# The four stages behind the experts move into the experts' block and are rewritten

**Profile.** How to read it: one execution, slowest core, us unless ns; L and a number is a source line. 1 busy time by engine, 2 the same in 40 slices (tenths; PEclk the granted TensorE clock), 3 DMA queues, 4 the chain that set the end, 5 groups by cost and what they waited for, 6 DMA issues and landing times. The chain is left out here.

```text
span 210.6 us, 3707 instructions; the slowest of 8 cores (208.6 to 211.2 us)
## 1 busy us (share of the span) xinstructions
PE 183.7 (87%) x1277; PEld 144.9 (69%) x1277; DVE 101.1 (48%) x352; ACT 94.9 (45%) x239; POOL 78.4 (37%) x116
## 2 busy tenths in 40 slices
PE   7998999999969899778899999999997799569760
PEld 2754587778758688655788999999974468444430
DVE  0202488789951414314963656566582144431430
ACT  5134203387744326536775556555513259404600
POOL 0000446787998121200585966556570000000000
PEclk9999999999985555899999999999999878656855
DMA  5999999100000000009992000000000000000001
GB/s 94 278 285 243 300 270 270 57 3 2 5 0 3 0 0 5 0 12 301 295 327 114 2 3 0 2 3 0 0 3 0 0 2 0 5 0 0 0 3 31
DMA packets 6087, 15.36 MB, mean 73 GB/s; under 512 B 2656, under 2 KB 4080, under 8 KB 5552
## 3 DMA queue, kind: packets, MB, share of 16 engines
q1 hardware_dynamic: 5776, 15.01, 24.7%
q10 hardware_dynamic: 288, 0.07, 0.1%
HBM read 14.95 MB, written 0.13 MB: 72 GB/s over the span
## 5 line engine op out<-in xcount | busy, mean ns | idle before, releaser
L2459 ACT ACTIVATE own_SG<-own_g_ps 128x264 f32<-128x264 f32 x46 | 18.0, 390 | 19.6 <-PE own_g_ps L2374 19.6
L2467 POOL TENSOR_TENSOR own_eWL<-own_W_late,own_eWH 128x256 fp32r<-128x256 f32 x28 | 20.6, 734 | 12.9 <-ACT own_eWH L2450 12.9
L2575 DVE TENSOR_TENSOR own_TP<-own_SG,own_u_ps 128x264 f32<-128x264 f32 x34 | 14.6, 429 | 20.1 <-ACT own_SG L2459 20.1
L2113 PEld LDWEIGHTS own_qk_bank<-own_wU,own_wqk 128*128 128x128 f32 x96 | 17.4, 271 | 5.5 <-issue 4.9
L2372 PE MATMUL own_g_ps<-own_Hh,own_eWH 128*128 128x264 f32 x46 | 19.4, 422 | 1.7 <-ACT own_SG L2459 0.6
L2113 PE MATMUL own_qk_bank<-own_wU,own_wqk 128*128 128x128 f32 (+1 forms) x96 | 19.4, 357 | 0.5 <-PEq L1871 0.3
L2569 DVE TENSOR_TENSOR own_TP<-own_TP,own_rb_ps 128x264 f32<-128x264 f32 x44 | 17.6, 421 | 0.0
L2306 ACT ACTIVATE own_PR<-own_s_bank,own_NM 128x80 f32<-128x80 f32 x48 | 11.7, 326 | 12.4 <-DVE own_NM L2203 12.3
L2260 POOL TENSOR_TENSOR own_eWL<-own_eW,own_eWH 128x256 fp32r<-128x256 f32 x14 | 9.8, 723 | 17.5 <-ACT own_eWH L2320 17.5
L2608 PE MATMUL own_acc<-own_TP,own_W_late 128*128 128x264 f32 x56 | 15.4, 389 | 0.5 <-DVE own_TP L2569 0.5
L2234 POOL TENSOR_TENSOR own_S<-own_S,own_cs 128x256 f32<-128x256 f32 x16 | 13.6, 853 | 4.2 <-DVE own_S L2188 4.2
(11 more groups left out here) (261 smaller groups left out, 405.3 us busy)
## 6 DMA issues: line engine op xcount, KB each, us to landing
own_W_late<-in_wm SPq DMA_DIRECT2D x1, 3840.0 KB, 20.4
own_eW<-in_wm SPq DMA_DIRECT2D x2, 768.0 KB, 7.9
own_eW<-in_wm SPq DMA_DIRECT2D x1, 1536.0 KB, 14.3
own_W_late<-in_wm SPq DMA_DIRECT2D x1, 1536.0 KB, 8.5
own_wqk<-in_wqk SPq DMA_DIRECT2D x1, 1024.0 KB, 7.9
own_wc<-in_cws SPq DMA_DIRECT2D x1, 768.0 KB, 14.3
own_wv<-in_wv SPq DMA_DIRECT2D x1, 512.0 KB, 10.1
own_wo<-in_wo SPq DMA_DIRECT2D x1, 512.0 KB, 10.6
```

The costliest lines, as they stand in the source:

```text
L2113: mm = nc.tensor.matmul(qk_bank[:, i % 2, h, 0:width(n, i)], a.wqk[:, 2 * i + h, :], queries(n, w.U) if is_query(i) else tokens(n), start= ...
L2459: nc.scalar.activation(SG[:, c % SGS, :], g_ps[:, c % GATES, :], ACT.Silu).then_inc(s_silu, 1)
L2467: nc.gpsimd.tensor_tensor(e.WL[:, c % SPLIT_SLOTS, :, :], loaded(c, slice(0, 2)), e.WH[:, c % SPLIT_SLOTS, :, :], ALU.subtract).then_inc(e ...
L2575: nc.vector.tensor_tensor(TP[:, c % RING, :], SG[:, c % SGS, :], u_ps[:, c % UPS, :], ALU.mult).then_inc(s_late, 1)
```

**Old kernel.**

- time, three runs: 212.71, 214.53, 220.65 us (median 214.53)
- the profiled execution: 212.95 us
- its span, slowest core (core 6): 211.2 us
- spans of the other cores: 208.6 to 210.8 us
- PE / DVE / ACT / POOL busy, share of the span: 87% / 48% / 45% / 37%
- last product of the experts' stage is added to the stream: 160.61 to 161.10 us
- result's store is issued: 204.40 us

**Computes.**

```python
h = _layernorm(x, axis=-1) * (1 + ca) + sa
x = x + ga * attn(h)      # attn below
h = _layernorm(x, axis=-1) * (1 + cb) + sb
x = x + gb * ffn(h)       # ffn below
...
def _forward(x, ...):     # attn
    xn = _rmsnorm(x, norm_w)
    x_f, x_b = (xn[..., :D_HALF], xn[..., D_HALF:])
    out_f, out_b = _mamba2(x_f, ...), flip(_mamba2(flip(x_b), ...))
    return x + concatenate([out_f, out_b]) @ op_w.T + op_b
...
# _mamba2: causal convolution over 4 taps, silu, dt = softplus(...), state scan, + x * D,
#          times silu(z), rmsnorm with gnorm_w, @ outp_w.T
...
def _L1_ffn_ref(x, w_router, b_router, w1, b1, w2, b2):
    prob = softmax(x @ w_router + b_router)              # 16 blocks of 32
    mask = top 4 of prob
    h = relu(einsum('nd,ebd->neb', x, w1b) + b1b)
    return einsum('neb,ebd,ne->nd', h, w2b, mask) + b2
```

**Change tried.** All four stages are taken out of their own blocks and appended to the streams of the experts' block, where they use its PSUM banks (`g_ps`, `u_ps`, `rb_ps`, `acc`, `small_ps`). What they compute is arranged anew:

- The double norm: the mean square of the modulated output is worked out from three column products of the centred input (`z.squares`, `z.crossed`, a constant), so the second root starts before the modulated output `H` exists. The halo's mask is a factor in the matmul that spreads the second scale (`z.kept`) and no longer two multiplications of `U`.
- The mixer's output weights are multiplied ahead by the gate and by the centring (`z.GCI`, `OCG`, `ZW`), so the next norm's centred input comes straight out of the mixer's last matmuls into `d3`; the stream itself (`o_ps`, `XG`) is formed beside it. The mixer's jobs run in the order (3, 1, 2, 0) and not (1, 2, 0, 3).
- The router and the first FFN matmul take weights multiplied by the norm's scale (`z.wr`, `z.w1`), and the norm's shift goes into their biases. The router's logits are taken from the unscaled `D3`.
- The block mask becomes 0 or -1, times a selector of 3e38 in the same PSUM accumulation as the hidden layer, ahead of the relu, which ScalarE and VectorE share.
- Preparations run on GpSimd: one set at the start of the experts' block, used there by two small matmuls and one ScalarE copy, and one behind the last weight split.

The core of the diff (the four removed functions stand above):

```diff
+    def gpsimd_first(pool):
+        done = 0
...
+        nc.gpsimd.tensor_tensor(z.squares[:, 1:2], z.C1, z.C1, mul).then_inc(z.s_p, 1)
+        nc.gpsimd.tensor_tensor(z.crossed[:, :], z.C1, z.S1, mul).then_inc(z.s_p, 1)
...
+    def gpsimd_last(pool):
+        mul = ALU.mult
+        gate, centre, shape = z.G1.broadcast_to([P, P]), z.C2, [WT, WTILES, WT]
+        nc.gpsimd.tensor_tensor(z.GCI[:, 0, :], g.center[:, :], gate, mul)
+        nc.gpsimd.tensor_tensor(z.GCI[:, 1, :], g.ident[:, :], gate, mul).then_inc(z.s_pre, 1)
+        pool.wait_ge(m.s_load, 16 * m.loads)
+        nc.gpsimd.tensor_tensor(z.kept[:, :, :], g.ident[0:WT, 0:WT].unsqueeze(1).broadcast_to(shape),
+                                m.exists[0:WT, :].unsqueeze(2).broadcast_to(shape), mul).then_inc(z.s_kept, 1)
+        nc.gpsimd.tensor_tensor(z.gob[:, :], z.G1, g.vec["op_b"], mul)
+        nc.gpsimd.tensor_tensor(z.gb2[:, :], z.G2, g.vec["b2"], mul).then_inc(z.s_kept, 1)
+        pool.wait_ge(f.s_load, 16 * f.loads)
+        nc.gpsimd.tensor_tensor(z.wr[:, :], f.wr[:, :], centre.broadcast_to([P, BLOCKS16]), mul)
+        nc.gpsimd.tensor_tensor(z.w1[:, :], f.w1[:, :], centre.broadcast_to([P, HID1]), mul).then_inc(z.s_w1, 1)
...
+    def tensor(pe):
+        pe.wait_ge(z.s_columns, 2)
+        nc.tensor.matmul(z.fixed_ps[:, 0:1], g.center[:, :], z.crossed[:, :], start=True, stop=True)
+        nc.tensor.matmul(z.fixed_ps[:, 1:2], g.ones[:, :], z.meansq[:, :], start=True, stop=True).then_inc(z.s_fixed, 1)
...
+def window_tail(nc, g, w, m, f, z, banks, sb, sem, out):
...
+    def tensor(pe):
...
+        pe.wait_ge(s_x, 1)
+        nc.tensor.matmul(d2, g.center[:, :], w.X[:, :], start=True, stop=True).then_inc(s_d, 1)
+        for t in range(WTILES):
+            nc.tensor.matmul(ms2[:, t, 2:3], w.X[:, t * WT:(t + 1) * WT], z.fixed[:, 0:1], start=True, stop=True)
+        pe.wait_ge(s_sq, 1)
+        for t in range(WTILES):
+            mm = nc.tensor.matmul(ms2[:, t, 0:2], SQ2[:, t * WT:(t + 1) * WT], z.squares[:, :], start=True, stop=True)
+        mm.then_inc(s_ms, 1)
+        pe.wait_ge(z.s_pre, 1)
+        nc.tensor.matmul(ocg_ps, m.op[:, :], z.GCI[:, :, :].rearrange("o a b -> o (a b)"), start=True, stop=True).then_inc(s_ocg, 1)
+        pe.wait_ge(s_inv, 1)
+        for t in range(WTILES):
+            mm = nc.tensor.matmul(r1[:, t * WT:(t + 1) * WT], R1[:, t:t + 1].broadcast_to([WT, P]), g.ident[0:WT, 0:WT],
+                                  start=True, stop=True)
+        mm.then_inc(s_r, 1)
+        pe.wait_ge(s_ocgev, 1)
+        for dr in range(DIRS):
+            mm = scale_mixer_weights(dr)
+        mm.then_inc(s_z, 1)
+        fill(nc, g, idle, TAIL_FILL[0])
+        pe.wait_ge(z.s_kept, 1)
+        pe.wait_ge(s_inv, 2)
+        for t in range(WTILES):
+            mm = nc.tensor.matmul(r2[:, t * WT:(t + 1) * WT], R2[:, t:t + 1].broadcast_to([WT, P]), z.kept[:, t, :],
+                                  start=True, stop=True)
+        mm.then_inc(s_r, 1)
+        fill(nc, g, idle, TAIL_FILL[1])
+
+        pe.wait_ge(z.s_taps, TAPS)
...
+        for J, c in enumerate(JOBS):
+            if J == 1:
+                pe.wait_ge(s_zev, DIRS)
+            if J == 3:
+                pe.wait_ge(s_ev, DIRS)
...
+        pe.wait_ge(s_xb, 2)
+        nc.tensor.matmul(d3, g.center[:, :], XB[:, :], start=True, stop=False, skip_group_check=True)
...
+            mm = nc.tensor.matmul(d3, ZW[:, dr, 0, :], YN[:, dr, :], start=False, stop=(dr == DIRS - 1), skip_group_check=True)
+        mm.then_inc(s_d3, 1)
+        fill(nc, g, ups[:, 0, :], TAIL_FILL[2])
+        pe.wait_ge(s_sq3, 1)
...
+        pe.wait_ge(z.s_w1, 1)
+        pe.wait_ge(s_d3c, 1)
+        for t in range(TS):
+            mm = nc.tensor.matmul(lg[:, t, :], D3[:, t * P:(t + 1) * P], z.wr[:, :], start=True, stop=True)
+        mm.then_inc(s_lg, 1)
+        pe.wait_ge(s_r3, 1)
+        for t in range(TS):
+            mm = nc.tensor.matmul(r3[:, t * P:(t + 1) * P], R3[:, t:t + 1].broadcast_to([P, P]), g.ident[:, :],
+                                  start=True, stop=True)
+        mm.then_inc(s_rs3, 1)
+        for dr in range(DIRS):
+            mm = nc.tensor.matmul(o_ps, ZW[:, dr, 1, :], YN[:, dr, :], start=(dr == 0), stop=(dr == DIRS - 1))
+        mm.then_inc(s_o, 1)
+        pe.wait_ge(s_xn3, 1)
+        for c in range(CH):
+            nc.tensor.matmul(h_ps[c], z.w1[:, c * P:(c + 1) * P], XN3[:, :], start=True, stop=False, skip_group_check=True)
+        pe.wait_ge(s_mk, 1)
+        for t in range(TS):
+            mm = nc.tensor.transpose(mt_ps[:, t, :], MK[:, t, :], f.identb[:, :])
+        mm.then_inc(s_mt, 1)
+        pe.wait_ge(s_mev, 1)
+        for c in range(CH):
+            nc.tensor.matmul(h_ps[c], f.sel[:, c * P:(c + 1) * P], MKT[:, :, :].rearrange("e t k -> e (t k)"),
+                             start=False, stop=True, skip_group_check=True).then_inc(s_hw, 1)
+        for c in range(CH):
+            pe.wait_ge(s_hr[c % 2], c // 2 + 1)
+            mm = nc.tensor.matmul(y_ps, f.w2[:, c, :], HR[:, c, :], start=(c == 0), stop=(c == CH - 1))
+        mm.then_inc(s_y, 1)
+
+    def scalar(act):
...
+        nc.scalar.preload_act_table(ACT.Sqrt)
+        act.wait_ge(s_d, 1)
+        nc.scalar.activation(SQ2[:, :], d2, ACT.Square).then_inc(s_sq, 1)
+        act.wait_ge(s_ms, 1)
+        nc.scalar.activation(ST1[:, :], ms2[:, :, 0], ACT.Sqrt, bias=g.eps5[0:WT]).then_inc(s_root, 1)
+        act.wait_ge(s_ocg, 1)
+        nc.scalar.activation(OCG[:, :, :].rearrange("k a b -> k (a b)"), ocg_ps, ACT.Copy).then_inc(s_ocgev, 1)
+        act.wait_ge(s_t, 3)
+        nc.scalar.activation(ST2[:, :], T2[:, :], ACT.Sqrt, bias=z.fixed[0:WT, 1:2]).then_inc(s_root, 1)
+        nc.scalar.preload_act_table(ACT.Exp)
+        act.wait_ge(s_z, 1)
+        for dr, gain in enumerate((g.vec["gn_f"], g.vec["gn_b"])):
+            nc.scalar.activation(ZW[:, dr, :, :].rearrange("k a b -> k (a b)"), z_ps[dr], ACT.Identity, scale=gain).then_inc(s_zev, 1)
...
+        act.wait_ge(s_d3, 1)
+        nc.scalar.activation(SQ3[:, :], d3, ACT.Square).then_inc(s_sq3, 1)
+        act.wait_ge(s_ms3, 1)
+        nc.scalar.activation(ST3[:, :], ms3, ACT.Sqrt, bias=g.eps5).then_inc(s_st3, 1)
+        nc.scalar.preload_act_table(ACT.Exp)
+        act.wait_ge(s_l, 1)
+        nc.scalar.activation(V[:, :, :], V[:, :, :], ACT.Exp).then_inc(s_exp, 1)
+        act.wait_ge(s_mt, 1)
+        nc.scalar.activation(MKT[:, :, :], mt_ps, ACT.Copy).then_inc(s_mev, 1)
+        for c in range(0, CH, 2):
+            act.wait_ge(s_hw, c + 1)
+            act.wait_ge(s_bias, 2)
+            nc.scalar.activation(HR[:, c, :], h_ps[c], ACT.Relu, bias=b1[:, c:c + 1]).then_inc(s_hr[0], 1)
...
+    def vector(dve):
...
+        nc.vector.scalar_tensor_tensor(out=w.X[:, :], in0=acc[:, 0:WIN], scalar=g.mod[:, 0, 5, 0:1], in1=w.X[:, :],
+                                       op0=ALU.mult, op1=ALU.add).then_inc(s_x, 1)
+        dve.wait_ge(s_sq, 1)
+        nc.vector.tensor_copy(D[:, :], d2).then_inc(s_dc, 1)
+        dve.wait_ge(s_root, 1)
+        nc.vector.reciprocal(R1[:, :], ST1[:, :]).then_inc(s_inv, 1)
+        dve.wait_ge(s_inv, 1)
+        nc.vector.tensor_tensor(T2[:, :], R1[:, :], ms2[:, :, 1], ALU.mult).then_inc(s_t, 1)
+        dve.wait_ge(s_t, 1)
+        nc.vector.tensor_tensor(T2[:, :], T2[:, :], ms2[:, :, 2], ALU.add).then_inc(s_t, 1)
+        dve.wait_ge(s_t, 2)
+        nc.vector.tensor_tensor(T2[:, :], T2[:, :], R1[:, :], ALU.mult).then_inc(s_t, 1)
+        dve.wait_ge(s_dc, 1)
+        dve.wait_ge(s_r, 1)
+        nc.vector.scalar_tensor_tensor(out=Hd[:, :], in0=D[:, :], scalar=z.C1, in1=r1, op0=ALU.mult, op1=ALU.mult).then_inc(s_hd, 1)
+        dve.wait_ge(s_root, 2)
+        nc.vector.reciprocal(R2[:, :], ST2[:, :]).then_inc(s_inv, 1)
+        dve.wait_ge(s_hd, 1)
+        nc.vector.tensor_scalar(w.H[:, :], Hd[:, :], z.S1, None, ALU.add).then_inc(s_h, 1)
+        dve.wait_ge(s_h, 1)
+        dve.wait_ge(s_r, 2)
+        nc.vector.scalar_tensor_tensor(out=w.U[:, :], in0=w.H[:, :], scalar=g.vec["norm_w"], in1=r2,
+                                       op0=ALU.mult, op1=ALU.mult).then_inc(s_u, 1)
...
+        nc.vector.tensor_copy(D3[:, :], d3).then_inc(s_d3c, 1)
+        dve.wait_ge(s_st3, 1)
+        nc.vector.reciprocal(R3[:, :], ST3[:, :]).then_inc(s_r3, 1)
+        dve.wait_ge(s_r3, 1)
+        dve.wait_ge(s_lg, 1)
+        over = lambda t: t[:, :].unsqueeze(2).broadcast_to(blocks)
+        choose(nc.vector.tensor_tensor(V[:, :, :], lg, over(R3), ALU.mult))
+        dve.wait_ge(s_bias, 2)
+        choose(nc.vector.tensor_tensor(V[:, :, :], V[:, :, :], br[:, :].unsqueeze(1).broadcast_to(blocks), ALU.add))
...
+        nc.vector.tensor_tensor(V[:, :, :], V[:, :, :], over(MX), ALU.subtract).then_inc(s_l, 1)
+        dve.wait_ge(s_d3c, 1)
+        dve.wait_ge(s_rs3, 1)
+        nc.vector.tensor_tensor(XN3[:, :], D3[:, :], r3, ALU.mult).then_inc(s_xn3, 1)
...
```

(68 more changed lines are left out.)

537 lines of the change are left out of this document (253 added, 284 removed).

**After the run.** Run time went down by 4.0%.

The changed kernel takes 204.35 us (median of 4 runs, 203.89 to 205.37) against 213.75 us (median of 4, 212.71 to 220.65). The ratio of the comparable runs is 0.9596, 95% interval 0.953 to 0.9662: faster by 4.0%.

What follows compares the result with a forecast made beforehand. The last 43.3 us before the store were taken as bound by a cross-engine chain of waits, not engine busy time. Savings of 4.3 + 4.2 + 3.3 - 1.7 + 0.5 = 10.6 us from some 213 gave 202.5 us, range 199.5 to 206.

Steps and rivals of the forecast that it cites:

- The double norm: Between experts and mixer: three small VectorE operations replace the second pass, table load and mask go ahead, one border falls; 4.3 us saved.
- The mixer up to the third norm's square: Gate job ahead, output weights ready early, centring in the last matmuls, a border with its table load gone; 4.2 us saved.
- From that square to the router's exponential: Third norm's root to router's exponential: spreading, scaling, modulation and the border leave the router's chain; 3.3 us saved.
- the hidden layer's matmuls: In the FFN: they start only after the scaled input and the stream's matmuls, so the mask's transpose waits; 1.7 us lost.
- ScalarE's pass over the output: At the kernel's end: the output's 0.47 us ScalarE pass falls away, counted as 0.5 us saved.
- A milder fall of the clock: Behind the experts: a smaller drop of TensorE's clock than in the strongest case, costing 1 to 3 us of the gain.
- the strongest case against: Half clock after the experts costs up to 11 us, preparation matmuls wait some 2 us for GpSimd; 215.5 us in all.

**Why the prediction was right, and where it wasn't.**

The change made the kernel faster by 4.0%, 204.35 us against 213.75, and the forecast was 202.5 us with a range of 199.5 to 206. The main cause of the gain is that links were taken out of one dependent chain across the engines, behind the experts: from the experts' last addition to the store a core needed 42.5 to 44.9 us, and now needs 30.7 to 37.0. With four parts of the change undone together (block borders back, second mean square taken from the modulated output, centring as a matmul of its own, router fed from the scaled input) the time was 216.27 us, ratio 1.0087 to the kernel before: without these four nothing of the gain is left. They are not all that works, though: the parts left standing still saved some 2 us in the mixer (19.9 us against 21.9 to 22.2 at the same mean clock of 0.65 to 0.67), and a lower clock elsewhere took it back.

The forecast was made from rows of core 6, and its savings are compared on core 6. That core ran at a mean clock of 0.84, 0.75, 0.63 and 0.70 in the four stretches before, and at 1.00, 0.90, 0.93 and 1.00 after, so part of the agreement is luck.

- The double norm was to save 4.3 us by dropping the second pass over the modulated output, the border and the mask. On core 6 it saved 4.3 (10.55 to 6.28); between cores of nearly the same clock 3.2. Putting the second mean square back alone cost 1.9 us of chain on a full-clock core.
- The mixer up to the third norm's square was to save 4.2 us; on core 6 it saved 4.1 (19.44 to 15.34), at like clock 3.4. Taking the centring out of the weights alone returned 1.3 us of it on the core with the best clock, the time of an addition and a matmul.
- From that square to the router's exponential 3.3 us were to go; on core 6 3.4 went (6.01 to 2.65), at like clock 2.5. Feeding the router from the scaled input again returned 1.6 us, and all borders back 1.1 us in this stretch.
- The step that failed: the hidden layer's matmuls, moved behind the scaled input, were to hold up the mask's transpose by 1.7 us. On seven of eight cores the transpose came 0.6 to 0.7 us behind the mask, against 0.24 before: a loss of 0.4 us. At full clock these matmuls took 1.9 us and not the 2.37 us of their row, recorded at a mean clock of 0.81; that is 0.5 us of the difference. Nor did they queue long behind the matmuls that form the stream, which had started before the scaled input was there: on core 6 they began 0.13 us after it. Only core 4, at half clock up to the start of these matmuls, waited 1.7 us.
- Behind the exponential the forecast counted 0.5 us more, for ScalarE's pass over the output, and that came: behind the last matmul it took 1.02 us to the store and takes 0.51. The steps of the top-4 choice took 0.3 us less. For the last eight matmuls it counted nothing: right on six cores (2.0 us before, 2.1 after), and on core 6 they went from 3.1 to 2.1 us because its clock had been 0.63. The mask ahead of the relu shortened nothing there: 1.6 us from the transpose to the first of these matmuls, as before. So this stretch saved 1.4 us on core 6 and 0.3 us on the six, where a loss of 1.2 was forecast, and on core 6 the whole saving was 13.1 us and not 10.6; at like clock it is 9.4.
- The step that was missing: the time is that of the slowest of eight cores, and the sum was made as if they kept pace. The kernel's spans lay within 2.6 us of each other before; in the profiled execution of the changed one they lie between 193.0 and 202.0. Three of its cores were granted 0.50 from 3.4 to 3.7 us behind the experts' last addition and need 35.5 to 37.0 us for the same instructions that take the others 30.7 to 32.1. The slowest core (core 6 before, core 4 now) issued its store at 204.40 us before and at 195.49 us now. Of these 8.9 us the chain gave 6.8 (43.8 to 37.0 us), and 2.1 us is that core 4 now came to the experts' last addition sooner than core 6 had before (158.5 against 160.6 us), out of stages that weren't changed. That the time came out 2 us from the forecast is in part luck too.
- A milder fall of the clock was named as costing 1 to 3 us. That the early fall comes with TensorE's idle time at the joint behind the experts is shown: three more matmuls on constants there, no arithmetic changed, and no core was at 0.50 within the first 16 us; the kernel took 202.20 us, ratio 0.9434 (0.9391 to 0.9478). The Trainium skill, "TensorE: Matmul & The Clock Gate", Part 1, says that the default state is throttled and that activity releases the throttle; this experiment agrees, with TensorE busy 3.80 of 4 us in place of 3.33 to 3.38.
- The preparation on GpSimd and TensorE inside the experts' block, put at 2 us in the strongest case against, cost 0.06 us on seven cores up to the first product into the accumulator. On core 5 this stretch took 0.7 us longer than before, and that core was at 0.50 in its first 2.7 us.

In time the four parts add up, within the intervals: undone singly they cost 1.9 (borders), 0.4 (second mean square), 2.3 (centring) and 0.7 points of the ratio (router; the second and the fourth within the intervals), 5.3 in sum, and together 4.9. The links alone are much less. At the rows that each edit touched they are 1.9 us (second mean square), 1.3 us (centring) and 1.6 us (router), while the best core's time from addition to store grew by 3.8, 3.7 and 3.0 us, by 3.2 with the borders back, and by 11.2 with all four. In the traces the clock goes with the difference: each wait that comes back leaves TensorE idle longer, and more of the remaining matmuls run at half clock. With the centring as a matmul of its own it shows most: 1.3 us of links, some 5 us of time by the ratios, and the FFN's last matmuls 3.5 to 3.9 us long instead of 2.1. That the clock accounts for all of the difference was not isolated.

**What to carry to other kernels.**

Where one dependent chain across the engines sets the end, a change can be costed link by link from start-to-start times, if the clock of each row is read with it: here the sum was 10.6 us and the links at like clock gave 9.4. Factors can be multiplied into weights while other work runs, for almost nothing (0.06 us here), and each takes a link out. Then ask what the shorter chain does to TensorE's idle time at its joints: on several cores the metric goes by the core with the worst clock, and three matmuls on constants at one joint were worth 2 us here. Price a group of matmuls at the clock that the new order will give it, not at the one that its row was recorded with.

**What the runs showed of the hardware that wasn't expected.**

- The same instructions with the same busy time met different clocks on different cores. In the changed kernel TensorE was busy 3.33 us of the first 4 on core 0, which fell to 0.50 (1.2 GHz) 3.4 us into them, and 3.33 us on core 1 and 3.38 us on core 6, which stayed at 1.00 (2.4 GHz) for 14 us more. The busy times read here don't tell them apart ahead of the fall.
- A third value stands between the two levels. With three matmuls on constants added behind the experts, six of eight cores were granted 0.81 for stretches of the mixer and the FFN, and two cores of the kernel before had it too. The Trainium skill, "TensorE: Matmul & The Clock Gate", Part 1, describes a peak-current limit that takes a whole die to 13/16 of the clock once three of its cores run dense matmuls. The value agrees (13/16 is 0.8125). For the whole die the traces agree only in part: in that run all four cores of one die had it but only two of the other, and in the kernel before two of one die.
- The stages ahead of the experts weren't changed, yet the moment at which the cores reached the experts' last addition spread from 155.0 to 161.3 us, 157.8 to 160.7 before. Core 5 was at 0.50 in the norm ahead of the experts, which took 6.4 us from its first square to the experts' first matmul, and 4.5 us on the other seven at 1.00. Such differences go into the slowest core's time whatever stands behind.
